# Loading wqkv between the two halves of the first sequence in a pre-norm retention and mixture-of-experts layer

## The chip, the cores and the metric

The kernel runs on all 8 cores of one Trainium2 chip as one program. Each core works on two of the sixteen sequences, and no core talks to another. The time is device microseconds of the slowest core. Each core has TensorE (PE, with its weight loads shown apart as PEld), VectorE (DVE), ScalarE (ACT), GpSimd (POOL) and SyncE (SP), which here does nothing but issue DMAs. ACT issues one DMA too.

## What is computed

The reference, cut to its core: a layer norm, retention attention with 16 heads of 8 channels and a decay per head, a group norm per head, a projection and the residual, then a second layer norm and a mixture of eight experts (the top two weighted) with a shared gated expert.

```python
x = L0_attn_x                                  # (16, 512, 128)
x = x + attn(layernorm(x), wq, wk, wv, wo, gn_w, gn_b)
x = x + ffn(layernorm(x), router_w, w1, w2, shared_gate_up, shared_down, shared_gate_w)

# attn
q, k, v = x @ wq.T, x @ wk.T, x @ wv.T         # in heads (B, H, T, 8)
scores = einsum('bhid,bhjd->bhij', q, k) * D   # D = gamma_h ** (i - j), causal
y = einsum('bhij,bhjd->bhid', scores, v)
y = groupnorm(y) * gn_w + gn_b
return y @ wo.T
```

## The kernel before

**How the work is cut.** A core has two sequences of 512 tokens (s = 0, 1). A sequence is four tiles of 128 tokens, taken in two halves of two tiles (h = 0, 1). Most steps are a small function of (s, h), and the program of each engine is a list of calls of such functions, written out by hand. Each engine runs its list strictly in that order. A step waits on semaphores for what it needs from another engine or from a DMA, and whatever stands behind it in that engine's list waits with it.

**The loads.** SP's list (from line 408, where the helper `load` issues every one of them) starts with the first half of sequence 0 (`xin[:, 0, 0:2]`, 128 KB), its second half (`xin[:, 0, 2:4]`, 128 KB), `wqkv` (the weights for queries, keys and values, 192 KB), `mats` (200 KB), sequence 1 (256 KB) and `state_decay` (224 KB). SP then waits until sequence 1 has landed and issues `w1` and the other weights. Each load up to `w1` has a semaphore of its own: `x_loaded[0]` and `x_loaded[1]` for the halves, `wqkv_loaded` for the weights. `in_wqkv` is the same tensor for all cores; `in_x` is each core's own.

**What the start of each engine's list is.** DVE: statistics, mean and variance of half 0 (`stats1`, L764; `mean1`, L774; `var1`, L780), the same three of half 1, then the normalisation of half 0 and of half 1 (`norm1`, L785), then `wqkv_low` (L746), `x_low` of both halves (L746), the statistics of sequence 1, and `q_decay` (L793). POOL gives the reciprocal root for a half (`rstd1`, L451) between its `var1` and its `norm1`. ACT: `wqkv_high` (L534) rounds wqkv to its high part, then `x_high` (L534) takes the transposed halves out of PSUM. PE: fifteen warm-up matmuls on zeros (`keep_warm`, L1345), the transposes of half 0 and of half 1 (L1156), four more warm-up matmuls, then the projections of half 0 (`project_qk_high`, L1167 and L1169, `project_kv`, L1146 to L1148, and `project_qk_low`, L1176: twelve matmuls of 256 columns) and of half 1 (twelve more).

**Who needs what.** A projection needs the high and the low part of wqkv, so it comes behind the load of wqkv, then ACT's rounding, then DVE's subtraction. It stands in PE's list behind the transposes of both halves, so it comes behind the load of half 1 too: statistics, variance, POOL's root, normalisation, transposes, four warm-ups. `q_decay` of half 0 follows the twelfth projection, and from there DVE and PE hand work to each other until the end.

Of the kernel before, what the change touches and what calls it, by code (L numbers as in the profile page):

```python
# [102 lines left out]
def preln_layer_kernel(nc, x_d, wqkv_d, wo_d, w1_d, w2_d, rw_d, gn_d, decay_d, ident_d, mats_d, sel_d, out_d):  # L103
# [10 lines left out]
    with ctx:  # L114
        def sb(name, shape, dt=f32):
            return ctx.enter_context(nc.sbuf_tensor(name, shape, dt))

        def sem(name):
            return ctx.enter_context(nc.semaphore(name))
# [14 lines left out]
        wqkv = sb("wqkv", [P, 3 * C])  # L134
# [126 lines left out]
        wqkv_loaded = sem("wqkv_loaded")  # L261
# [107 lines left out]
        def tile_summed(s, t):  # L369

            return (dve_out, 1) if (s, t) == LAST else (pool_out, s * NT + t + 1)
# [33 lines left out]
        @block.sync  # L405
        def _(sp):
            def load(dst, src, loaded):
                sp.dma_start(dst, src).then_inc(loaded, 16)

            def store(s, h):  # L410
                sp.wait_ge(*tile_summed(s, 2 * h + 1))
                sp.dma_start(out_v[s][:, h], res[:, s, 2 * h:2 * h + 2]).then_inc(out_stored, 16)

            def store_tile(s, t):
                sp.wait_ge(*tile_summed(s, t))
                sp.dma_start(out_v[s][:, t // 2, t % 2], res[:, s, t]).then_inc(out_stored, 16)

            load(xin[:, 0, 0:2], x_v[0][:, 0], x_loaded[0])
            load(xin[:, 0, 2:4], x_v[0][:, 1], x_loaded[1])
            load(wqkv[:], wqkv_d, wqkv_loaded)  # L420
            load(mats[:], mats_d, mats_loaded)
            load(xin[:, 1].rearrange("p (h n) c -> p h n c", n=2), x_v[1], x_loaded[2])
            load(state_decay[:], decay_d.rearrange("p (n c) -> p n c", c=CHUNK), tables_loaded)
            sp.wait_ge(x_loaded[2], 16)
            load(w1, w1_d, w1_loaded)
            for dst, src in ((avg8, sel_d), (gnp, gn_d), (wo, wo_d), (rw, rw_d), (w2, w2_d)):
                load(dst[:], src, ffn_loaded)
            store(0, 0)
            store(0, 1)
            store(1, 0)  # L430
            store_tile(1, 2)
            store_tile(1, 3)
            sp.wait_ge(out_stored, 16 * 5)
# [1075 lines left out]
```

## Time and profile before

| | before |
|---|---|
| time, median of 3 runs (lowest to highest) | 79.31 us (79.08 to 79.34) |
| the profiled execution's own time | 79.34 us |
| its span on the slowest core (core 0) | 77.6 us |
| spans of the eight cores | 76.2 to 77.6 us |
| mean granted TensorE clock of the eight cores | 0.949 to 0.978 |
| PE, PEld, DVE, ACT, POOL busy on core 0 | 67.4, 55.5, 58.7, 40.7, 36.7 us |
| bytes moved by core 0 | 3.26 MB |

Between the profiled time and its span lie 1.7 us that are outside the first and last instruction. "Busy" says little here by itself: each engine's list has stretches in which it waits, and what counts is which wait ends last. The chain of waits follows the end of the program back, step by step, to what released each instruction, so it names those waits.

### The profile page before, as it was taken

The page shows a single profiled execution, that of the slowest core. Times are in us where ns is not written, and L with a number is a line of the kernel's source. Part 1 is how long each engine was busy: PE and PEld are TensorE (multiplying, and loading weights), DVE is VectorE, ACT ScalarE, POOL GpSimd, SP SyncE. Part 2 cuts the span into 40 slices and gives each one's busy share as a digit, 9 for nine tenths or more (in the row PEclk, how much of TensorE's full clock was granted, in tenths as well). Part 3 has the DMA queues.
Part 4 walks back from the last instruction along what each step waited for, and adds up shares of the span by engine and source line. Part 5 has one row for each costly group of instructions (what it writes and reads, how often), then busy time and mean ns, then how long its engine had stood idle before and what let it go on. Part 6 is the DMA issues. An engine that isn't in the chain of part 4 may idle for free.

```text
span 77.6 us, 2206 instructions; the slowest of 8 cores (76.2 to 77.6 us)
## 1 busy us (share of the span) xinstructions
PE 67.4 (87%) x819; PEld 55.5 (72%) x819; DVE 58.7 (76%) x240; ACT 40.7 (52%) x109; POOL 36.7 (47%) x52
## 2 busy tenths in 40 slices
PE   4998899984999952999799999999999999999900
PEld 2444886853788732888469888999998889999900
DVE  1374899999999699875995858979924996648950
ACT  6604186935774596002073499855432999374400
POOL 6070048995997089308600200231860034859860
PEclk9999999999999997555999999999999999999999
DMA  0977077700000000000000000000001000010022
GB/s 8 195 169 234 23 264 209 244 5 0 13 0 8 0 0 4 0 0 8 0 0 8 0 0 0 0 0 4 0 8 68 0 0 0 0 68 0 0 72 68
DMA packets 2730, 3.26 MB, mean 42 GB/s; under 512 B 544, under 2 KB 2464, under 8 KB 2720
## 3 DMA queue, kind: packets, MB, share of 16 engines
q1 hardware_dynamic: 2576, 3.06, 14.3%
q8 instruction: 6, 0.10, 0.5%
q10 hardware_dynamic: 144, 0.07, 0.3%
q14 instruction: 4, 0.03, 0.1%
HBM read 2.60 MB, written 0.52 MB: 40 GB/s over the span
## 4 chain that ended last, share of the span: by engine, by line
PE 65%; DVE 14%; DMA 7%; issue 5%; ACT 2%; POOL 2%; SPq 1%; POOLq 1%; ACTq 0%; DVEq 0%
PE bank L1337 19%; DMA wqkv<-in_wqkv 7%; PE bank L1146 7%; PE bank L1273 6%; PE bank L1147 6%; PE bank L1148 6%; PE bank L1246 4%; PE bank L1289 4%; PE bank L1204 3%; DVE x2n L918 2%; PE bank L1303 2%; PE bank L1220 2%; DVE state_m L835 2%; DVE xn L785 2%; PE bank L1314 1%
## 5 line engine op out<-in xcount | busy, mean ns | idle before, releaser
L1337 PEld LDWEIGHTS bank<-w,hh 128*128 128x128 f32 x144 | 17.2, 192 | 0.5
L1337 PE MATMUL bank<-w,hh 128*128 128x128 f32 x144 | 17.4, 275 | 0.0
L989 DVE SCALAR_TENSOR_TENSOR res<-bank,cw,res 128x128 f32<-128x128 f32 x24 | 8.3, 345 | 2.7 <-PE bank L1337 2.7
L464 POOL TENSOR_TENSOR sm<-sm,mats 128x512 f32<-128x512 f32 x8 | 10.0, 1278 | 0.1
L481 POOL TENSOR_TENSOR accs<-accs 128x256 f32<-128x256 f32 x7 | 5.1, 730 | 10.3 <-ACT accs L651 7.5
L643 ACT ACTIVATE hh<-bank 128x512 f32<-128x512 f32 x16 | 8.9, 609 | 0.3
L651 ACT ACTIVATE accs<-bank,cw 128x128 f32<-128x128 f32 x21 | 6.2, 368 | 4.8 <-PE bank L1337 4.7
L1246 PE MATMUL bank<-qt,state_m 64*64 64x128 f32 x56 | 5.0, 326 | 3.4 <-issue 2.1
L1246 PEld LDWEIGHTS bank<-qt,state_m 64*64 64x64 f32 x56 | 4.0, 166 | 4.8 <-issue 2.6
L474 POOL TENSOR_TENSOR rs<-ve,mhalf 128x2 f32<-128x2 f32 x4 | 2.8, 702 | 9.6 <-DVE ve L911 9.6
L1146 PE MATMUL bank<-x2T_hi,w_hi 128*128 128x512 f32 x16 | 6.8, 428 | 0.0
L1345 PE MATMUL bank<-idle_in 128*128 128x384 bf16 x19 | 5.8, 481 | 1.1 <-DVE idle_in L996 1.1
L578 ACT ACTIVATE qbd<-qt,mats 128x256 f32<-128x256 f32 x11 | 5.1, 500 | 2.5 <-DVE qt L793 2.4
L1147 PE MATMUL bank<-x2T_lo,w_hi 128*128 128x512 f32 x16 | 6.3, 395 | 0.0
L1148 PE MATMUL bank<-x2T_hi,w_lo 128*128 128x512 f32 x16 | 6.3, 394 | 0.0
L451 POOL TENSOR_TENSOR rs<-ve,mhalf 128x2 f32<-128x2 f32 (+1 forms) x3 | 2.4, 815 | 7.6 <-DVE ve L780 7.6
L989 DVE SCALAR_TENSOR_TENSOR accs<-bank,cw,accs 128x128 f32<-128x128 f32 x17 | 5.8, 343 | 0.0
L534 ACT ACTIVATE sm<-bank 128x512 f32<-128x512 f32 x8 | 4.6, 595 | 1.9 <-PE bank L1204 1.9
L1273 PE MATMUL bank<-sm,vbd 64*32 64x128 f32 x256 | 5.6, 310 | 0.0
L821 DVE TENSOR_TENSOR sm<-bank,mats 128x512 f32<-128x512 f32 x8 | 5.1, 678 | 0.0
L1345 PEld LDWEIGHTS bank<-idle_in 128*128 128x128 bf16 x19 | 2.4, 133 | 3.5 <-issue 2.2
L469 POOL TENSOR_TENSOR grs<-gve,mhalf 128x1 f32<-128x1 f32 x2 | 1.1, 567 | 8.0 <-DVE gve L887 8.0
(121 smaller groups left out, 154.6 us busy)
## 6 DMA issues: line engine op xcount, KB each, us to landing
hh<-in_w SPq DMA_DIRECT2D x1, 640.0 KB, 4.6
w<-in_w SPq DMA_DIRECT2D x1, 576.0 KB, 5.6
out<-res SPq DMA_DIRECT2D x3, 128.0 KB, 1.7
xin<-in_x SPq DMA_DIRECT2D x2, 128.0 KB, 2.6
xin<-in_x SPq DMA_DIRECT2D x1, 256.0 KB, 5.7
state_decay<-in_decay SPq DMA_DIRECT2D x1, 224.0 KB, 5.8
mats<-in_mats SPq DMA_DIRECT2D x1, 200.0 KB, 5.5
wqkv<-in_wqkv SPq DMA_DIRECT2D x1, 192.0 KB, 5.2
```

What stands on the lines that cost most here:

```text
L464: nc.gpsimd.tensor_tensor(weighed(s, p, g), weighed(s, p, g), rep(causal, 2 * HQ), ALU.mult).then_inc(pool_s, 1)
L481: nc.gpsimd.tensor_tensor(acc[:, 0:2, :], acc[:, 0:2, :], acc[:, 2:4, :], ALU.add).then_inc(pool_moe, 1)
L643: nc.scalar.activation(out, bank("up", s, n)[:, :], ACT.Silu).then_inc(act_silu, 1)
L651: nc.scalar.activation(accs[:, t % 2, n, :], tile(bank("down", s, t, 2), n), ACT.Copy, scale=cw[:, s, t, e:e + 1]).then_inc(act_moe, 1)
L989: nc.vector.scalar_tensor_tensor(acc, y, w, acc, ALU.mult, ALU.add).then_inc(dve_moe, 1)
L1146: nc.tensor.matmul(out, w_hi, x_hi, start=True, stop=False)
L1147: nc.tensor.matmul(out, w_hi, x_lo, start=False, stop=False)
L1148: return nc.tensor.matmul(out, w_lo, x_hi, start=False, stop=True)
L1246: nc.tensor.matmul(by_head(out), state_m[rows, s, n, :], rep(qt[rows, s, own:own + CHUNK], 2), start=start, stop=False, skip_group_check=True)
L1273: last = nc.tensor.matmul(by_head(bank("y", s, p, c)[rows, (t % 2) * PAIRED:(t % 2) * PAIRED + PAIRED]), vbd[keys, s, t, j, rows], weighed ...
L1337: mm = nc.tensor.matmul(tile(bank("down", s, t, g), n), tile(hh[:, s, e, :], t), tile(w2, e), start=True, stop=True)
L1345: nc.tensor.matmul(banks[WARM_BANK][:, 0:3 * P], idle_in[:, 0:P], idle_in[:], start=True, stop=True)
```

## The change

SP issues the load of wqkv second instead of third, so that it stands between the two halves of sequence 0. Nothing else moves: sizes, destinations, semaphores and all later loads are as they were.

```diff
             load(xin[:, 0, 0:2], x_v[0][:, 0], x_loaded[0])
+            load(wqkv[:], wqkv_d, wqkv_loaded)
             load(xin[:, 0, 2:4], x_v[0][:, 1], x_loaded[1])
-            load(wqkv[:], wqkv_d, wqkv_loaded)
             load(mats[:], mats_d, mats_loaded)
```

SP's list before, from its start. The two loads of xin in one row are the halves of sequence 0, the third is sequence 1; `hh<-in_w` is w1.

```order
L405 UNCONDITIONAL_BRANCH [waits barrier_Pool_Activation_PE_DVE_SP_release]
L408 DMA xin<-in_x 128x256 x2
L408 DMA wqkv<-in_wqkv 128x384
L408 DMA mats<-in_mats 128x400
L408 DMA xin<-in_x 128x2x256
L408 DMA state_decay<-in_decay 128x448
L408 DMA hh<-in_w 128x1280 [waits x_loaded2]
```

The same place of SP's list after the change:

```order
L405 UNCONDITIONAL_BRANCH [waits barrier_Pool_Activation_PE_DVE_SP_release]
L408 DMA xin<-in_x 128x256
L408 DMA wqkv<-in_wqkv 128x384
L408 DMA xin<-in_x 128x256
L408 DMA mats<-in_mats 128x400
L408 DMA xin<-in_x 128x2x256
L408 DMA state_decay<-in_decay 128x448
```

The load of half 1 has changed places with the load of wqkv; everything from mats on stands where it stood.

DVE's list is the same in both kernels. This is the piece, in rows 7 to 17, in which it waits for half 1 (`x_loaded1`) and for the rounded weights (`act_whi`):

```order
L764 BN_STATS st<-xin 128x6 [waits x_loaded1]
L764 BN_STATS st<-xin 128x6
L750 MEMSET carriers 128x1 [waits ln1_stats]
L774 BN_AGGR mv<-st 128x2 x2
L780 TENSOR_SCALAR ve<-mv 128x2 [waits ln1_mean]
L785 TENSOR_SCALAR xn<-xin,mv,rs 128x128 [waits ln1_rstd]
L785 TENSOR_SCALAR xn<-xin,mv,rs 128x128
L785 TENSOR_SCALAR xn<-xin,mv,rs 128x128 [waits ln1_rstd]
L785 TENSOR_SCALAR xn<-xin,mv,rs 128x128
L746 TENSOR_TENSOR wqkv_lo<-wqkv,wqkv_hi 128x384 [waits act_whi]
```

Nothing moved here: the wait for half 1 stands ahead of the normalisation of half 0 and ahead of wqkv's low part in both.

## Rows read from the trace of the kernel before

**Rows 1.** The chain of waits on core 0: start us, us, what

```profile
1.64 5.25 DMA wqkv<-in_wqkv
...
6.90 0.53 ACT wqkv_hi L534
...
8.07 0.38 PE bank L1167
...
9.84 0.42 DVE qt L793
...
19.36 1.09 PE bank L1273 x64
...
28.44 2.14 issue
...
34.13 1.97 PE bank L1273 x64
```

**Rows 2.** Timeline of core 0: start us, us, engine, line, operation, idle before it

```profile
0.73 0.86 SPq L408 DMA_DIRECT2D xin<-in_x  x2
...
1.11 4.98 PE L1345 MATMUL bank<-idle_in 128*128 128x384 bf16 x15 [1.11 <-DVE idle_in L996]
...
4.05 0.49 DVE L764 BATCH_NORM_STATS2 st<-xin 128x6 f32<-128x128 f32 x2
...
6.80 0.81 PE L1345 MATMUL bank<-idle_in 128*128 128x384 bf16 x4
```

**Rows 3.** The chain of waits on core 1, same columns as rows 1

```profile
4.88 0.78 POOL rs L451
...
5.69 0.62 DVE xn L785 x2
...
6.79 0.65 PE bank L1345 x4
...
8.96 0.42 DVE qt L793
```

**Rows 4.** Timeline of core 1, same columns as rows 2

```profile
3.83 0.48 DVE L764 BATCH_NORM_STATS2 st<-xin 128x6 f32<-128x128 f32 x2
...
5.50 0.41 PE L1156 MATMUL bank<-ident,xn 128*128 128x128 f32 x2
5.57 0.52 ACT L534 ACTIVATE wqkv_hi<-wqkv 128x384 fp32r<-128x384 f32 x1 [2.40 <-DMA wqkv<-in_wqkv]
```

**Rows 5.** The cores: span and mean granted clock of cores 0 and 1

```profile
core 0: 77.6 us, clock 0.956
core 1: 76.7 us, clock 0.955
```

**Rows 6.** Landing of the three loads of xin on core 0, after their issue

```profile
DMA to landing us min/median/max: 2.4/2.9/5.7
```

**Rows 7.** DMA issues of core 0: what, KB, us from issue to landing

```profile
state_decay<-in_decay SPq DMA_DIRECT2D x1, 224.0 KB, 5.8
mats<-in_mats SPq DMA_DIRECT2D x1, 200.0 KB, 5.5
wqkv<-in_wqkv SPq DMA_DIRECT2D x1, 192.0 KB, 5.2
```

**Rows 8.** Timeline of core 6: ACT's rounding of wqkv

```profile
6.62 0.52 ACT L534 ACTIVATE wqkv_hi<-wqkv 128x384 fp32r<-128x384 f32 x1 [3.46 <-DMA wqkv<-in_wqkv]
```

**Rows 9.** Windows of core 0: engines' busy us, PEclk (granted clock), DMA share, GB/s

```profile
28.00:32.00 4.00, 1.86 (x23) 1.48 (x20) 3.90 (x7) 2.20 (x8) 3.62 (x3) 0.75 0.01 2
32.00:38.00 6.00, 6.00 (x122) 4.94 (x120) 4.35 (x18) 0.45 (x2) 2.79 (x3) 0.60 0.01 3
```

**Rows 10.** Windows of core 7, same columns as rows 9

```profile
28.00:32.00 4.00, 2.26 (x15) 1.96 (x16) 3.63 (x7) 1.47 (x4) 2.79 (x3) 0.68 0.01 2
32.00:38.00 6.00, 4.60 (x123) 3.50 (x121) 5.38 (x23) 0.83 (x3) 2.93 (x3) 0.93 0.01 3
```

**Rows 11.** The page's 40 slices of core 0: granted clock in tenths

```profile
PEclk9999999999999997555999999999999999999999
```

## The prediction

> **What bounds the kernel now.** I read the chain of waits first, since it says which load the start hangs on. On core 0, the slowest core, it runs through the load of wqkv: issued at 1.64, landed at 6.88, then ACT's rounding (6.90), DVE's subtraction, the first projection at 8.07, and DVE's first use of the projections, `q_decay`, at 9.84 [rows 1]. From 6.88 to 8.07 that is 1.19 us, and nothing in it can be moved by a load other than wqkv. Then I looked for the same place on a core where wqkv lands sooner. On core 1 ACT's rounding starts at 5.57 [rows 4], and there the chain no longer passes through wqkv. It passes through half 1 of x: POOL's root, the normalisation, the transposes, four warm-ups, `q_decay` at 8.96 [rows 3]. So two roads end at the first projection, and they are close. From the start of half 1's statistics, 3.83 on core 1 [rows 4], to `q_decay` the road of x takes 8.96 - 3.83 = 5.13 us. On core 0 these statistics start at 4.05 without waiting for the load [rows 2], so x would let `q_decay` start at 4.05 + 5.13 = 9.18, and wqkv makes it 9.84. **The road of x has 0.66 us to spare on core 0 and nothing on core 1.**
>
> What does `q_decay` weigh at the end? It starts 0.88 us sooner on core 1 than on core 0, and the spans are 76.7 and 77.6 us at the same mean clock, 0.955 and 0.956 [rows 5]. A delay at this place goes through to the end whole.
>
> **How the loads land.** The landings of core 0 come from issue times and durations. The first load is issued at 0.73 and the third, wqkv, at 1.64 [rows 1, 2], so one load follows the other by about 0.45 us. The halves of sequence 0 land after 2.4 and 2.9 us [rows 6], at about 3.1 and 4.0. wqkv lands at 6.9 [rows 1], mats (5.5 us after its issue) at 7.6, sequence 1 (5.7 us) at 8.3, state_decay (5.8 us) at 8.8 [rows 6, 7]. All land in the order of their issue, and wqkv is the one with a jump in front of it: 2.9 us behind half 1, though its 192 KB are less than mats' 200 KB, which took 0.7 us more. The time is thus lost in wqkv's own transfer, and what stands behind it pays for it as well. It differs between cores: rounding starts between 6.62 and 6.90 on the four even cores (core 6 is the earliest of them, [rows 8]) and from 5.57 on the odd ones [rows 4].
>
> **The change, part by part.**
> *wqkv one place earlier.* It is issued 0.43 us sooner and has 128 KB less ahead of it. It should land about 0.43 us sooner, at about 6.45 on core 0. That alone would be worth 0.43 us on the even cores, and nothing on a core like core 1, which doesn't wait for it.
> *Half 1 one place later.* It now stands behind wqkv, so it is issued 0.43 us later, but what counts is what it queues behind. The bytes of half 0, wqkv and half 1 together are those that before had landed at 6.88 on core 0. If loads keep landing in order, half 1 now lands where wqkv did, at 6.88, instead of at 4.0. The bounds: it can't land before about 4.5 (4.03 plus its later issue), and not much after 6.9. I take the upper end, since every landing of the trace kept the order and mats, sequence 1 and state_decay all came late behind wqkv. The new start of `q_decay` on core 0 is 6.88 + 0.02 + 5.13 = 12.03, against 9.84: **+2.19 us**. On core 1, by the rounding at 5.57, it is 5.57 + 5.13 = 10.70 against 8.96: +1.74 us. The even cores stay the slowest.
> *What hides behind it.* Nothing new covers this. DVE's list has the statistics of half 1 ahead of the normalisation of half 0, so half 0, which has landed at 3.1, doesn't run ahead either: its transposes come 5.50 - 3.83 = 1.67 us after half 1's statistics start [rows 4]. `wqkv_low` stands behind both normalisations, so the weights' sooner landing is lost in DVE's queue. Mats, sequence 1 and state_decay have the same bytes ahead of them and should land as before, while what reads them starts later than before; SP's wait for sequence 1, and w1 behind it, stay where they are.
> *The clock.* PE's fifteen warm-ups end at 1.11 + 4.98 = 6.09 [rows 2]. The first transposes of core 0 would come at 6.90 + 1.67 = 8.57, so PE stands idle for 2.5 us, then has only four transposes up to the warm-ups. Before the change it was idle there for far less. In the trace the granted clock is full over the start of core 0 [rows 11], but after the idle stretch of 2.14 us at 28.44 [rows 1] it is 0.75 over 28 to 32 and 0.60 over 32 to 38 [rows 9], time at the lower level, 1.2 instead of 2.4 GHz. On core 0 that is 2 x 0.25 x 4 + 2 x 0.40 x 6 = 6.8 us, on core 7 2 x 0.32 x 4 + 2 x 0.07 x 6 = 3.4 us [rows 10]. The new idle stretch is longer than that one, so I expect the same after it, now over the projections, where PE is on the path. The price: the 64 matmuls of L1273 take 1.09 us at the full and 1.97 us at the lower level [rows 1], 1.8 times. The projections of half 0 take about 1.67 us of the 1.77 from 8.07 to 9.84, those of half 1 as much, and the four warm-ups 0.65 on core 1 [rows 3] against 4 x 0.33 = 1.33 at the pace of the first fifteen. All of it low: 0.7 + 2 x 1.67 x 0.8 = 3.4 us. None: 0. A low stretch of 3.4 us that fell whole on PE's work would cost 3.4 x (1 - 1/1.8) = 1.5 us. Part of it passes before PE has work, so I take **+1.2 us**.
>
> **The sum**, against the profiled execution's own 79.34 us (span 77.6; the median of the runs, 79.31, is the same within 0.03): 79.34 + 2.19 + 1.2 = 82.7 us.
>
> **The rivals.**
> *A, the clock holds.* Only the swap of the landings counts: 79.34 + 2.19 = 81.5 us. For it: PE did not lose its clock at the start of core 0 [rows 11], and the two levels change at times that differ from core to core. Against it: an idle stretch of 2.14 us was enough at 28.44. It needs the clock to hold on every even core.
> *B, half 1 passes wqkv.* If half 1's transfer isn't held up by wqkv's slow one, it lands at about 4.5, `q_decay` could start at 4.5 + 5.13 = 9.63, and the weights' road gives 9.84 - 0.43 = 9.41. The kernel would be **faster** on core 0, by 0.2 us, at 79.1 us; it pays as long as half 1 lands before 9.84 - 5.13 = 4.71. Against it: mats, which stood behind wqkv in the same way, landed behind it on core 0.
> The Trainium skill, DMA: Bandwidth & Descriptors, Queues, rings and completion order, says that each DMA engine takes the descriptors of a ring in order, but that a later one may finish its write before an earlier one, so that completion isn't in order over a queue. By the first half of the rule the sum stands; by the second it would be rival B; the trace's landings, 3.1, 4.0, 6.9, 7.6, 8.3 and 8.8 in the order of issue, agree with the first.
> *C, half way.* wqkv's slow transfer holds up only some of the 16 DMA engines for long, and half 1 is late by those alone, or wqkv itself loses less time when it starts sooner. Half 1 would land between 4.7 and 6.4; each 0.1 us ahead of 6.88 takes 0.1 from the 2.19. With a landing at 5.3, `q_decay` starts at 5.3 + 5.13 = 10.43, 0.59 us late, and the time is 79.9 with the clock held. All times from 79.6 to 80.9 are this case.
>
> **How the numbers follow.** The forecast (swap and clock) 0.60, rival A 0.24, rival C 0.09, rival B 0.07. The likeliest gives 82.7. The range reaches from A with half 1 landing 0.43 us sooner, 81.5 - 0.43 = 81.1, less 0.2 for other cores, to a longer low stretch, two thirds of the 3.4: 79.34 + 2.19 + 2.5 = 84.0; that is 80.9 to 84.1. A measurement of this kernel can tell about 0.3%, 0.24 us. Faster by more than that: the better end of B, 0.03. Within it: the rest of B and a little of C, 0.06. Slower: 0.91.
>
> **What would show it.** Right: half 1's statistics on core 0 wait for their load until about 6.9 and on core 1 until about 5.6; the chain of waits starts with xin instead of wqkv on every core; wqkv's rounding starts near 6.45 and is followed by a pause of over 2 us before DVE subtracts; PE is idle from 6.1 to 8.5; the granted clock dips below 1.00 somewhere in 8 to 14 us, and `q_decay` starts at 12 or later. Wrong: half 1's statistics start by 4.7 (rival B); or the clock stays at 1.00 up to 28 us (rival A).

## The result, and the profile after

The changed kernel takes 82.31 us (median, 81.83 to 82.76) where the kernel before takes 79.14 us, a ratio of 1.040 (95% interval 1.037 to 1.043): 3.2 us slower. The forecast was 82.7 us. The total is close, but it is made up differently from what I wrote: two terms are off by about 1 us each, in opposite directions, and that their errors cancel is luck. In some executions of each kernel the cores of one half of the chip run at a lower granted clock and take longer; the ratios and their intervals leave those executions out, the medians of the experiments do not.

The profiled execution took 82.32 us; its slowest core is core 4. The cores (span and mean granted clock) answer to rows 5:

```profile
core 0: 80.1 us, clock 0.933
core 1: 77.4 us, clock 0.975
core 2: 80.5 us, clock 0.932
...
core 4: 80.5 us, clock 0.979
```

Core 1 is the one to look at beside the others. It has the same program and the same kind of loads, and is 3 us shorter. The chain of waits on core 4 answers to rows 1 and 3 (start us, us, what):

```profile
1.64 4.20 DMA xin<-in_x
...
5.86 0.49 DVE st L764 x2
...
6.91 0.74 POOL rs L451
...
7.68 0.61 DVE xn L785 x2
...
8.34 0.69 PE bank L1156 x2
9.03 1.28 PE bank L1345 x4
10.30 0.21 PE bank L1167
10.52 0.21 PE bank L1169
...
14.77 0.42 DVE kT L799
...
31.85 2.14 issue
...
37.38 1.25 PE bank L1273 x64
```

It starts with half 1 of x instead of wqkv and takes the road of x, as forecast. Half 1 landed at 1.64 + 4.20 = 5.84. Two things in it were not in the chain before: the four warm-ups take 1.28 us instead of 0.65 [rows 3], and the projections follow each other at 0.21 us instead of 0.12. The timeline of core 4 has the two loads' readers and `q_decay`, and answers to rows 2 and 4:

```profile
3.90 0.52 ACT L534 ACTIVATE wqkv_hi<-wqkv 128x384 fp32r<-128x384 f32 x1 [0.74 <-DMA wqkv<-in_wqkv]
...
5.86 0.49 DVE L764 BATCH_NORM_STATS2 st<-xin 128x6 f32<-128x128 f32 x2 [1.65 <-DMA xin<-in_x]
...
7.49 0.66 PE L1156 MATMUL bank<-ident,xn 128*128 128x128 f32 x2 [1.39 <-DVE xn L785]
...
8.20 0.55 DVE L746 TENSOR_TENSOR wqkv_lo<-wqkv,wqkv_hi 128x384 fp32r<-128x384 f32 x1
...
12.98 0.42 DVE L793 TENSOR_TENSOR qt<-bank,mats 128x256 f32<-128x256 f32 x1 [2.28 <-PE bank L1176]
```

wqkv was in SBUF by 3.9, not by 6.45 as I had forecast, and ACT had rounded it by 4.4. DVE took it up at 8.20: the weights lay there for almost four microseconds, because `wqkv_low` stands behind both normalisations. `q_decay` starts at 12.98, against 9.84 [rows 1].

The clock is best read on core 0 in windows (columns as in rows 9):

```profile
6.00:8.00 2.00, 0.41 (x2) 0.20 (x2) 1.58 (x10) 0.04 (x1) 0.73 (x1) 0.95 0.65 200
8.00:10.00 2.00, 1.63 (x7) 1.06 (x7) 1.59 (x6) 0.76 (x2) 0.00 (x0) 0.50 0.70 210
10.00:12.00 2.00, 2.00 (x14) 2.00 (x13) 0.73 (x4) 0.00 (x0) 0.00 (x0) 0.69 0.50 165
12.00:14.00 2.00, 1.85 (x22) 1.67 (x21) 1.64 (x10) 1.60 (x5) 0.66 (x1) 1.00 0.85 300
```

PE was busy for 0.41 us between 6 and 8, and from 8 to over 11 the granted clock is at the lower level, 1.2 GHz, right over the warm-ups and the first projections. There the projections are 0.21 us apart, and from 11.5 on, at the higher level, 0.12 us. Core 4 never got the higher level before it needed it: its fifteen warm-ups take 4.98 us, 0.33 us each, and its matmuls stay 0.21 us apart until 13.7. Its windows print 1.00 all the same:

```profile
8.00:10.00 2.00, 1.81 (x8) 1.09 (x7) 1.59 (x6) 0.81 (x2) 0.00 (x0) 1.00 0.45 98
```

So a printed 1.00 ahead of the first change of the clock doesn't tell the level; the spacing of the matmuls does. Core 1 kept the higher level over this whole stretch.

### The profile page after: what moved, and what is told of

Read it like the earlier page. It is cut to its first block, busy times and chain, and to the rows that moved or that the text cites. A ratio compares the mean times of both kernels' runs of the same rounds, so it can differ in the third digit from the quotient of the medians.

```text
span 80.5 us, 2206 instructions; the slowest of 8 cores (77.4 to 80.5 us)
## 1 busy us (share of the span) xinstructions
PE 68.8 (85%) x819; PEld 56.4 (70%) x819; DVE 59.2 (74%) x240; ACT 41.1 (51%) x109; POOL 36.6 (45%) x52
## 4 chain that ended last, share of the span: by engine, by line
PE 67%; DVE 14%; DMA 5%; issue 5%; POOL 2%; ACT 1%; SPq 1%; POOLq 1%; ACTq 0%
PE bank L1337 18%; PE bank L1146 7%; PE bank L1147 6%; PE bank L1148 6%; DMA xin<-in_x 5%; PE bank L1273 5%; PE bank L1246 4%; PE bank L1289 4%; DVE x2n L918 3%; PE bank L1204 3%; DVE xn L785 2%; PE bank L1303 2%; PE bank L1220 2%; PE bank L1345 2%; DVE state_m L835 2%
## 5 line engine op out<-in xcount | busy, mean ns | idle before, releaser
L481 POOL TENSOR_TENSOR accs<-accs 128x256 f32<-128x256 f32 x7 | 5.1, 729 | 10.3 <-ACT accs L651 7.5
L1246 PE MATMUL bank<-qt,state_m 64*64 64x128 f32 x56 | 4.4, 298 | 3.5 <-issue 2.1
L1345 PE MATMUL bank<-idle_in 128*128 128x384 bf16 x19 | 6.5, 526 | 1.1 <-DVE idle_in L996 1.1
L451 POOL TENSOR_TENSOR rs<-ve,mhalf 128x2 f32<-128x2 f32 (+1 forms) x3 | 2.4, 814 | 10.7 <-DVE ve L780 10.7
L1246 PEld LDWEIGHTS bank<-qt,state_m 64*64 64x64 f32 x56 | 3.4, 143 | 4.6 <-issue 2.4
L1273 PE MATMUL bank<-sm,vbd 64*32 64x128 f32 x256 | 4.9, 279 | 0.0
```

What stands on the lines that cost most here:

```text
L481: nc.gpsimd.tensor_tensor(acc[:, 0:2, :], acc[:, 0:2, :], acc[:, 2:4, :], ALU.add).then_inc(pool_moe, 1)
L1246: nc.tensor.matmul(by_head(out), state_m[rows, s, n, :], rep(qt[rows, s, own:own + CHUNK], 2), start=start, stop=False, skip_group_check=True)
L1273: last = nc.tensor.matmul(by_head(bank("y", s, p, c)[rows, (t % 2) * PAIRED:(t % 2) * PAIRED + PAIRED]), vbd[keys, s, t, j, rows], weighed ...
L1345: nc.tensor.matmul(banks[WARM_BANK][:, 0:3 * P], idle_in[:, 0:P], idle_in[:], start=True, stop=True)
```

## The experiments

**More warm-ups.** To take the clock's price away and leave the late landing, PE's idle stretch is filled with seven more warm-ups ahead of the first transposes and two between the transposes.

```diff
-WARM_UP = 15
+WARM_UP = 22
             transpose_x(0, 0)
-            keep_warm(0)
+            keep_warm(2)
             transpose_x(0, 1)
```

> The changed kernel with seven more warm-up matmuls ahead of the first transposes (22 instead of 15) and two between the transposes of the two halves, so that PE is not left idle while half 1 is in flight. My theory: of the 3.2 us that the change costs, about half is TensorE's granted clock, which fell after PE's idle stretch (from 6.1 to about 7.5 us on the slowest core) and stayed low over the projections. With the stretch filled the granted clock is 1.00 from about 6 to 28 us, the projections run 0.12 us apart instead of 0.21, and only the late landing of half 1 is left: 80.2 to 80.8 us. The rival: the clock would fall anyway, or its price is hidden behind DVE's work; then the time stays at 82.0 to 82.6. If the seven matmuls themselves push the transposes back, it ends above 82.6.

Measured: 80.86 us, 1.014 (1.004 to 1.024) of the kernel before. The interval was wide, so it was run again later beside the changed kernel.

> The first experiment again (the changed kernel with 22 instead of 15 warm-up matmuls and two between the transposes), beside the changed kernel on the same chip and in more rounds, since its interval was wide (1.004 to 1.024). Expected: 1.4% above the kernel before, and 2.0 to 2.3 us below the changed kernel; the rival, that the clock is worth half of it or less, gives less than 1.2 us below it.

> The changed kernel itself, as the other side of that comparison: 1.040 of the kernel before, 82.1 to 82.6 us where the kernel before takes 79.1 to 79.5.

Measured: 80.66 us and 1.0165 (1.0125 to 1.0205) with the warm-ups, 82.78 us and 1.043 (1.038 to 1.048) without, against 79.19 us before. The difference of the ratios, 0.0268 x 79.19 = 2.1 us, give or take 0.5 by the two intervals, is the clock's; what is left, 0.0165 x 79.19 = 1.3 us (1.0 to 1.6), is the late landing's. The chain of waits on the slowest core of the run with more warm-ups:

```profile
1.64 4.72 DMA xin<-in_x
6.38 0.49 DVE st L764 x2
...
9.29 0.65 PE bank L1345 x4
9.94 0.12 PE bank L1167
10.06 0.12 PE bank L1169
...
11.48 0.42 DVE qt L793
```

Half 1 landed later here, at 6.36, than on the slowest core of the profiled changed kernel, and yet `q_decay` starts 1.5 us sooner. From the statistics to `q_decay` it is 11.48 - 6.38 = 5.10 us, the 5.13 that core 1 had before. With the warm-ups this stretch takes 5.06 to 5.10 us on all eight cores; in the profiled changed kernel it takes 5.10 us on core 1 and 6.2 to 7.1 us on the other seven. On core 3 of the changed kernel in the same set of runs, where half 1's statistics start at 6.11, the chain shows the other pace, first low and then high:

```profile
9.28 1.28 PE bank L1345 x4
10.56 0.21 PE bank L1167
...
11.41 0.21 PE bank L1146
11.62 0.18 PE bank L1147
11.80 0.12 PE bank L1148
...
12.62 0.42 DVE qt L793
```

**Fewer warm-ups in the kernel before.** The clock from the other side: the order of the loads is not touched.

```diff
-WARM_UP = 15
+WARM_UP = 1
```

> The kernel before with one warm-up matmul instead of fifteen ahead of the first transposes; the loads and all else as before. It prices the clock at the start without any change of the loads: every landing and every start up to the first projection (7.1 to 8.1 us) should be as before, and PE runs the projections at the lower level. Theory: the price in the changed kernel, about 2 us on the cores whose clock was low over the projections, is the clock's alone. Then this run shows matmuls of the projections 0.21 us apart instead of 0.12, q_decay of half 0 at 10.5 to 11.5 instead of 9.0 to 9.8, and a time of 81.0 to 82.5. The rival: DVE's and the loads' waits hide the slower PE: 79.2 to 80.

Measured: 81.6 us against 79.78, a ratio of 1.020 (1.009 to 1.032), or 0.020 x 79.78 = 1.6 us. The timeline of its core 0, on PE:

```profile
7.74 1.48 PE L1345 MATMUL bank<-idle_in 128*128 128x384 bf16 x4
8.77 0.67 PE L1167 MATMUL bank<-xT_hi,wqkv_hi 128*128 128x256 f32 x1
9.24 0.41 PE L1169 MATMUL bank<-xT_hi,wqkv_lo 128*128 128x256 f32 x1
```

The four warm-ups take 1.48 us instead of 0.81 [rows 2]. This execution is not free of late loads: on core 0 the statistics of half 1 wait until 4.78, and on core 2, its slowest (79.9 us), until 5.15, though half 1 was the second load:

```profile
5.15 0.49 DVE L764 BATCH_NORM_STATS2 st<-xin 128x6 f32<-128x128 f32 x2 [0.95 <-DMA xin<-in_x]
```

Without these two cores the longest span is 78.8 us against 77.6 in the profiled kernel before, 1.2 us more. So in the old order of the loads a low clock over the projections costs 1.6 us with these late loads in it and about 1.2 us without (the interval of the ratio allows 0.7 to 2.5 us). DVE and the loads do not hide it.

**Mats third.** Does the slow transfer belong to wqkv or to the third place?

```diff
-            load(wqkv[:], wqkv_d, wqkv_loaded)
             load(mats[:], mats_d, mats_loaded)
+            load(wqkv[:], wqkv_d, wqkv_loaded)
```

> The kernel before with mats and wqkv exchanged: half 0, half 1, mats, wqkv. It asks whether the slowness goes with the bytes of wqkv or with the third place. If it goes with the place (what the changed kernel's trace suggests: there wqkv as the second load landed at 3.7 to 5.0 and half 1 as the third at 5.3 to 6.5), mats now lands at 5.5 to 6.9 and wqkv, fourth, 0.5 to 1.0 us behind it, at 6.4 to 7.7, where mats landed before: the first projection moves by 0.7 to 1.0 us and the time is 79.9 to 80.3. If it goes with wqkv's bytes, mats lands at about 4.6 and wqkv at 6 to 7, as before: 79.1 to 79.5.

Measured: 79.98 us, 1.0068 (1.0032 to 1.0103). The loads of its core 1 (KB, us from issue to landing):

```profile
mats<-in_mats SPq DMA_DIRECT2D x1, 200.0 KB, 4.9
wqkv<-in_wqkv SPq DMA_DIRECT2D x1, 192.0 KB, 5.2
```

Mats, now third and issued where wqkv was [rows 1, 1.64], lands at about 6.5, and wqkv 0.75 us behind it; on the eight cores mats lands at 5.4 to 6.7. ACT's rounding starts at 7.31 on core 1 and between 5.92 and 7.74 on the eight cores. The slowness goes with the place. The time moved by 0.5 us, a little less than the 0.7 to 1.0 us that were expected for the first projection.

**The rest held.** Is the third load slow because others stand behind it? In both orders SP waits for the third load before it issues mats.

```diff
+            sp.wait_ge(x_loaded[1], 16)       # in the changed kernel; wqkv_loaded in the one before
             load(mats[:], mats_d, mats_loaded)
```

> The changed kernel, in which SP waits for half 1 to land before it issues mats, sequence 1 and state_decay. The theory of the loads behind: the third load of the queue (wqkv before, half 1 after) is slow because three more loads are issued behind it while it is in flight. Then half 1 lands at about 4.2 to 4.5 instead of 5.3 to 6.5, the first projection of half 0 starts at about 7.6, and mats and sequence 1 land about 2 us later than they did. The theory of the time: what is read between about 3 and 5.5 us is slow whatever stands behind it; then half 1 still lands at 5.3 to 6.5 on most cores, and mats, issued only then, lands at about 8, sequence 1 near 9. By the first theory the time is 79 to 80 us, by the second 82.3 to 83.5.

> The kernel before, in which SP waits for wqkv to land before it issues mats, sequence 1 and state_decay. The same two theories in the old order. Loads behind: wqkv lands at about 4.5 on every core instead of 5.5 to 6.9, every core is then bound by half 1's road (statistics at 3.9, first projection at 7.1 to 7.2), and the slowest core gains the 0.9 us that it was behind core 1: 78.2 to 78.6 us if mats, which q_decay needs at 8.9, is there in time. Time: wqkv still lands at 5.5 to 6.9, mats lands at 8 to 9.5 and q_decay waits for it or nearly so: 79.1 to 80.

Measured: 81.84 us, 1.032 (1.024 to 1.041), and 80.56 us, 1.011 (0.9995 to 1.023); neither interval tells the held kernel from the same order without the hold. Half 1's statistics start between 5.19 and 5.58 on the eight cores of the first, wqkv's rounding between 5.25 and 5.65 on those of the second. The earliest and the latest of each (cores 1 and 7 of the changed order, cores 3 and 6 of the old one; the lines of the program are one further down):

```profile
5.19 0.49 DVE L765 BATCH_NORM_STATS2 st<-xin 128x6 f32<-128x128 f32 x2 [1.19 <-DMA xin<-in_x]
...
5.58 0.49 DVE L765 BATCH_NORM_STATS2 st<-xin 128x6 f32<-128x128 f32 x2 [1.58 <-DMA xin<-in_x]
```

```profile
5.25 0.53 ACT L535 ACTIVATE wqkv_hi<-wqkv 128x384 fp32r<-128x384 f32 x1 [2.08 <-DMA wqkv<-in_wqkv]
...
5.65 0.53 ACT L535 ACTIVATE wqkv_hi<-wqkv 128x384 fp32r<-128x384 f32 x1 [2.48 <-DMA wqkv<-in_wqkv]
```

Both theories hold in part. With nothing behind it the third load still doesn't land before 5.2 (so not "at about 4.5"), but the late cores, up to 6.5 and 6.9 otherwise, are gone. So the late end goes with the loads behind. The early end doesn't, and these two runs don't show its cause. The gain on the late cores was spent again. In the changed order the clock was low over the projections on cores 0, 5 and 6, where `q_decay` starts at 11.8 to 12.1 instead of 10.3 to 10.7. In the held kernel of the old order the chain on core 5 shows another place:

```profile
5.98 3.60 DMA xin<-in_x
...
10.48 0.32 DVE qt L794
```

Sequence 1, issued late, landed at 9.58, and its statistics stand ahead of `q_decay` in DVE's list.

**Half 0 first.** The changed order can only pay if something uses wqkv early. Here half 0 goes ahead on DVE and PE; once with the loads of the changed kernel, once with those before.

```diff
-            stats1(0, 1)
-            mean1(0, 1)
-            var1(0, 1)
             norm1(0, 0)
-            norm1(0, 1)
             wqkv_low()
+            stats1(0, 1)
+            mean1(0, 1)
+            var1(0, 1)
             x_low(0, 0)
+            norm1(0, 1)
             x_low(0, 1)
+            q_decay(0, 0)
             stats1(1, 0)
             stats1(1, 1)
-            q_decay(0, 0)
...
-            transpose_x(0, 1)
             keep_warm(4)
             project_qk_high(0, 0)
             project_kv(0, 0)
             project_qk_low(0, 0)
+            transpose_x(0, 1)
             project_qk_high(0, 1)
```

> The changed kernel with half 0 carried on its own: DVE normalises half 0 and makes wqkv's low part ahead of half 1's statistics, PE projects half 0 ahead of half 1's transposes, and q_decay of half 0 stands ahead of the statistics of sequence 1. In the changed kernel wqkv is in SBUF at 3.7 to 5.0 us, and nothing used it until 8. If what the change lost is that everything waits for half 1, then the projections of half 0 start at about 6.7 us instead of 8.6 to 10.5, PE has no idle stretch of 2 us, the granted clock stays up at the start, and q_decay of half 0 starts at about 8.5; half 1's projections, bound by its landing at 5.3 to 6.5 and its own road of 3.3 us, end at about 11, where they ended before. Expected: 78.3 to 79.5 us, near or under the kernel before. The rival: DVE's list, not the loads, binds the start, and the new order makes half 1 later still: 80.5 to 82.

> The same lists of DVE and PE as in the run with half 0 first, but with the loads in the order before (half 0, half 1, wqkv). Here wqkv, third, lands at 5.5 to 6.9, so half 0 cannot be projected before 6.8 to 8.1, and half 1, which has been there since 4, waits in DVE's list behind wqkv's low part. If the early landing of wqkv is worth something once the lists can use it, this is slower than the same lists with wqkv second, by 0.5 to 1.5 us: 79.5 to 80.5 us. If the order of the loads doesn't matter with these lists, both give the same time.

Measured: with wqkv second 80.07 and 80.38 us, against 79.43 to 80.38 for the kernel before; two executions give no interval (the median of all four is 81.09 us). With wqkv third it was 1.039 (1.029 to 1.050), from executions of 82.02 and 82.42 us. Both came out slower than their expected ranges. So with these lists the early wqkv is worth about 2 us, more than the expected 0.5 to 1.5; in the lists of the kernel before it is worth nothing. Neither beats the kernel before. The timeline of DVE on the slowest core with wqkv second:

```profile
8.07 0.60 DVE L785 TENSOR_SCALAR xn<-xin,mv,rs 128x128 f32<-128x128 f32 x2 [0.50 <-POOL rs L451]
9.64 0.43 DVE L746 TENSOR_TENSOR xT_lo<-bank,xT_hi 128x256 fp32r<-128x256 f32 x1 [0.96 <-ACT xT_hi L534]
9.98 0.41 DVE L793 TENSOR_TENSOR qt<-bank,mats 128x256 f32<-128x256 f32 x1
```

DVE is idle for almost 1 us ahead of `x_low` of half 1, with `q_decay` behind it.

**Half 0 first, tuned.** `q_decay`, `keys_decay` and `tokens_decay` of half 0 fill that gap, ACT keeps half 0's values ahead of half 1's `x_high`; once as it is, once with the rest of the loads held.

```diff
             norm1(0, 1)
+            q_decay(0, 0)
+            keys_decay(0, 0)
             x_low(0, 1)
-            q_decay(0, 0)
+            tokens_decay(0, 0)
             stats1(1, 0)
             stats1(1, 1)
             mean1(1, 0)
             var1(1, 0)
-            tokens_decay(0, 0)
-            keys_decay(0, 0)
```

> Half 0 first with the loads of the changed kernel, and the idle time that the last such run showed on DVE (0.96 us ahead of x_low of half 1, while the projections of half 0 were done at 8.9) filled: q_decay and keys_decay of half 0 stand ahead of x_low of half 1, tokens_decay of half 0 behind it, and ACT keeps the values of half 0 ahead of half 1's x_high. Expected: q_decay of half 0 at about 9.0 instead of 10.0, the second q_decay 0.6 to 0.8 us sooner than in that run, and a time of 0.992 to 1.003 of the kernel before: the early wqkv is then used as well as the old order used early x. The rival: the start of half 1, bound by its load at 5.3 to 6.6 and its road of 3.3 us, sets the time whatever stands in between; then it stays at 1.005 to 1.01.

> The same, and SP waits for half 1 before it issues mats, sequence 1 and state_decay. In the earlier held runs the third load landed at 5.2 to 5.6 on all cores instead of 5.3 to 6.9, and mats at 7.6 to 8.2, which q_decay at 9 doesn't feel. If half 1's landing binds the slowest core, this gains 0.5 to 0.9 us on the run without the hold: 0.985 to 0.997 of the kernel before. If the later landing of sequence 1 (8.7 to 9.8) is felt by its statistics in DVE's list, the gain is lost, and it comes out at 1.00 to 1.01.

Measured: 1.015 (1.011 to 1.020) and 1.013 (1.009 to 1.017), both above what even their rivals allowed. Neither gain came, though `q_decay` does start at 8.87 on the slowest core of the first. Its chain of waits shows what took over:

```profile
8.87 0.42 DVE qt L793
...
10.29 0.78 DVE st L764 x4
...
11.77 1.02 POOL rs L451
12.81 1.44 DVE xn L785 x4
```

The statistics of sequence 1 had slipped to 10.2, and POOL's root of 1.0 us, hidden before, now stood on the chain. An earlier `q_decay` is no gain if the work pushed behind it is due as well.

**Statistics of sequence 1 in the gap.**

```diff
             norm1(0, 1)
+            stats1(1, 0)
             q_decay(0, 0)
             keys_decay(0, 0)
             x_low(0, 1)
-            tokens_decay(0, 0)
-            stats1(1, 0)
             stats1(1, 1)
             mean1(1, 0)
             var1(1, 0)
+            tokens_decay(0, 0)
```

> Half 0 first, once more with DVE's list changed. The tuned run showed q_decay of half 0 at 8.9 as meant, but its chain now waited for POOL's root of sequence 1 (1.0 us from 11.8), because that sequence's statistics had moved to 10.2. Here the first half of these statistics fills DVE's idle time at 8.1 to 8.9, ahead of q_decay, and the rest stands ahead of tokens_decay. Expected: the root starts at about 10.9, the normalisation of sequence 1 at about 12.0 instead of 12.8, and 0.7 to 0.9 us come off: 1.003 to 1.008 of the kernel before, against 1.015 for the tuned run. Below 1.000 only if the slowest cores, whose half 1 lands at 6.2 to 6.6, gain as well. The rival: the statistics wait for sequence 1's landing (7.6 to 8.4) in front of q_decay and give back what they save: 1.012 to 1.018.

Measured: 79.53 us, 1.003 (1.0005 to 1.0056) of the kernel before, as expected. The chain on its core 4:

```profile
8.94 0.42 DVE qt L793
...
12.16 1.21 DVE xn L785 x4
```

The root is hidden again. With wqkv second and the lists rearranged for it, the kernel is back to 0.3% (at most 0.6%) above the kernel before and almost 4% under the changed one, but not ahead.

## Why the prediction held, and which steps did not

1. **The chain changes from wqkv to half 1, and nothing covers it.** Right. The chain starts with xin, the road from its statistics to `q_decay` is 5.10 us where the clock holds, and DVE's list keeps the early weights waiting. With half 0 first the same early weights are worth about 2 us.
2. **Landing of wqkv: 6.45.** Wrong. The rounding starts at 3.90 on core 4, and at 3.69 to 5.04 on the eight cores. I took the slow transfer for wqkv's own ("the time is thus lost in wqkv's own transfer"). It was the third load's, whichever that is: wqkv, half 1 or mats.
3. **Landing of half 1: 6.88 on the even cores, +2.19 us.** The mechanism was right, the size was not. On core 4 its statistics start at 5.86; by the same sum `q_decay` would start at 5.86 + 5.13 = 10.99, or +1.15 us. The run with more warm-ups gives 1.3 us at the end. The 2.19 put half 1 where wqkv had landed on core 0, 6.88, the latest landing of one execution, and took the even cores to stay the late ones. In the profiled changed kernel the statistics start between 5.3 and 6.5, on core 0 at 5.89, and in the later set of runs the latest were cores 6 (6.33) and 3 (6.11).
4. **The clock: +1.2 us.** A low clock over the projections was right, its size too small and its way only partly right. It measured 2.1 us, and on core 4 it is 12.98 - 10.99 = 1.99 us up to `q_decay`. I had the clock full at the start, from the nines of rows 11, and lost after the idle stretch. Rows 2 speak against it: the first fifteen warm-ups take 0.33 us each and the later four 0.20, so the clock was low at the start and had risen only by 6.8. In the changed kernel it had risen on core 0 by 6, fell after the idle stretch and was back at 11.2, behind the fourth projection; there it costs 12.33 - (5.89 + 5.13) = 1.31 us, about what I had written. On core 4 it had not risen at all until 13.7, over all twelve projections of half 0, and nothing dipped below a printed 1.00; by the sign that I had named for rival A, a clock of 1.00 up to 28 us, this core would have counted for A. The slowest of eight cores sets the time, and I had priced only a stretch that passes partly before PE has work. In the later set of runs the slowest, core 6 at 80.8 us, was such a core too, with `q_decay` at 13.45. Core 2, as long as core 4 at 80.5 us, came there by the other road: the latest landing, statistics at 6.52, and 12.82 - (6.52 + 5.13) = 1.17 us of clock.
5. **Everything arrives at the end whole.** Not quite. On core 4 the 2.14 us of "issue" start at 31.85 instead of 28.44 [rows 1], 3.4 us later, and the span is 2.9 us longer. About 0.5 us is given back in the middle, where this core's clock was low for a shorter time: the matmuls of L1273 at 37.38 take 1.25 us instead of 1.97.
6. **Rivals.** A (clock holds, 81.5) happened on core 1 alone, at 77.4 us, and did not decide the time of the slowest core. B needed half 1 before 4.71; no core of the profiled changed kernel had it before 5.28. C (wqkv loses less when it starts sooner, half 1 between 4.7 and 6.4) is what the landings did, together with the clock's price, which I had not given it. The upper bound, 84.0, has a slip: two thirds of 3.4 are 2.3, not 2.5, which gives 83.8; nothing hangs on it.

The Trainium skill, DMA: Bandwidth & Descriptors, Queues, rings and completion order, lets a later load finish its write ahead of an earlier one on an engine. The landings here agree with its other half, descriptors taken in order: wqkv by 3.9 and half 1 by 5.84 on core 4, in the order of issue. The same page of the Trainium skill, Latency and other measured facts, gives an HBM access 0.2 us on average and 2 us at high load. Whether that is what holds up the third load no run here shows.

**Still open:** what is slow in the loads between 3 and about 5.3 us. It is not the bytes of wqkv (mats and half 1 had it too), and loads queued behind go only with the late end. Holding back seven of the eight cores, or issuing the third load later, was not tried, so neither the other cores' loads nor the two loads ahead are ruled out.

## What to carry to other kernels

Before moving a load forward, ask what stands in the readers' lists ahead of its first use. If that is the thing moved back, the earlier landing buys nothing and the later one costs in full. Add the clock to the price whenever the new wait leaves PE idle just ahead of its work, and test it by filling the wait with warm-ups. A slow transfer seen in one order of loads should be charged to its place before it is charged to its bytes.

## What the runs showed of the hardware that I had not expected

- The third load of the start lands late whichever it is: wqkv 5.5 to 6.9 before, half 1 5.3 to 6.5 after, mats 5.4 to 6.7 when it was third; over all the profiled runs with loads behind it, 5.0 to 7.1. The load in second place lands at 3.5 to 4.1 as half 1 before and at 3.7 to 5.0 as the larger wqkv after; over all the profiled runs, 3.3 to 5.2.
- With nothing behind it, the third load landed within 0.4 us on all eight cores (5.2 to 5.6, 5.25 to 5.65), instead of within 1.2 to 1.4.
- On core 0 of the changed kernel PE stood idle for 2.2 us, from 5.3 to 7.5, and by 8 the granted clock had fallen; on core 4 it stood idle for 1.4 us, and the clock had not risen before. With the stretch filled the projections ran 0.12 us apart on the slowest core.
- Ahead of the first change of the clock the windows print 1.00 at the lower level too: 1.00 on core 4 with the projections 0.21 us apart, 0.50 on core 0 with the same spacing.
